# The filter stage of a four-layer image model, in sixteen units of 32 channel pairs with three buffers in place of eight of 64 with two

### Which function is being tuned?

```python
a = jnp.pad(denumerator, ((0, 0), (0, 0), (1, 0), (1, 0)), constant_values=1.0)
b = jnp.pad(numerators, ((0, 0), (0, 0), (0, 0), (1, 0), (1, 0)), constant_values=0.0)
H_truncated = jnp.fft.rfft2(b, s=(l1, l2)) / jnp.fft.rfft2(a, s=(l1, l2))
h_truncated = jnp.fft.irfft2(H_truncated, s=(l1, l2))
H = jnp.fft.rfft2(h_truncated, s=(2 * l1, 2 * l2))
H_full = h0 + H[0]
X = jnp.fft.rfft2(x, s=(2 * l1, 2 * l2), axes=(-3, -2))
Y = jnp.einsum('...hwi,ijhw->...hwj', X, H_full)
y = jnp.fft.irfft2(Y, s=(2 * l1, 2 * l2), axes=(-3, -2))
...
x = x + _L0_conv_ref(_gn(x), ...)     # uses such a filter
x = x + _L1_conv_ref(_gn(x), ...)     # patch mixer
x = x + _L2_conv_ref(_gn(x), ...)     # 3 x 3 convolution
x = x + _L3_conv_ref(_gn(x), ...)     # uses such a filter
```

### Which lines change?

A unit is 32 channel pairs instead of 64, and there are sixteen. The width of a block in frequencies is doubled (8 in place of 4), so that an elementwise operation keeps its size, and a unit has 9 blocks, not 18. A unit's first transform still has 17 matmuls, of 64 columns each instead of 128. The intermediates between the engines (`den`, `sq`, `mag`, `rec`, `straight`, `crossed`) have three buffers instead of two. The table `taps_q` is reordered for it, and the loops of each engine run over sixteen units.

```diff
-    QUARTERS, PAIRS = 8, 64
-    NB, OCTETS, CHUNKS = 18, 9, 8
-    CHUNK_AT = {4: 0, 5: 1, 6: 2, 7: 3, 12: 4, 13: 5, 14: 6, 17: 7}
-    LAG_GROUPS = {1: range(0, 3), 2: range(3, 6), 3: range(6, 8), 9: range(8, 11), 10: range(11, 14), 11: range(14, 16)}
-    SLOT_UNITS = {4: range(0, 3), 5: range(3, 6), 6: range(6, 9), 7: range(9, 12), 8: range(12, 16), 12: range(16, 19),
-                  13: range(19, 22), 14: range(22, 25), 15: range(25, 28), 16: range(28, 30), 17: range(30, 32)}
+    UNITS, PAIRS = 16, 32
+    NB, SETS, CHUNKS, DEEP = 9, 5, 4, 3
+    CHUNK_AT = {4: 0, 5: 1, 6: 2, 8: 3}
+    LAG_GROUPS = {1: range(0, 3), 2: range(3, 6), 3: range(6, 8)}
+    SLOT_UNITS = {4: range(0, 3), 5: range(3, 6), 6: range(6, 9), 7: range(9, 12), 8: range(12, 16)}
...
-        den = sb("den", [128, 2, 4, 2, PAIRS])
-        sq = sb("sq", [128, 2, 4, 2, PAIRS])
-        mag = sb("mag", [128, 2, 4, PAIRS])
-        rec = sb("rec", [128, 2, 4, PAIRS])
-        straight = sb("straight", [128, 2, 4, 2, PAIRS])
-        crossed = sb("crossed", [128, 2, 4, 2, PAIRS])
+        den = sb("den", [128, DEEP, 8, 2, PAIRS])
+        sq = sb("sq", [128, DEEP, 8, 2, PAIRS])
+        mag = sb("mag", [128, DEEP, 8, PAIRS])
+        rec = sb("rec", [128, DEEP, 8, PAIRS])
+        straight = sb("straight", [128, DEEP, 8, 2, PAIRS])
+        crossed = sb("crossed", [128, DEEP, 8, 2, PAIRS])
...
-        ab = ps("ab", [128, 8, 2, 2, PAIRS])
+        ab = ps("ab", [128, 16, 2, 2, PAIRS])
...
-                mm = nc.tensor.matmul(mid(bank)[:, m], taps_q[:, b], taps_ab[:, q], start=True, stop=True)
+                mm = nc.tensor.matmul(chunk(bank)[:, m], taps_q[:, b], taps_ab[:, q], start=True, stop=True)
...
-                        mm = nc.tensor.matmul(ab[:, 2 * r:2 * r + 2, part], taps_p[32 * r:32 * r + 32, part],
-                                              rows[32 * r:32 * r + 32, 2 * octet:2 * octet + 2], start=True, stop=True)
+                        mm = nc.tensor.matmul(ab[:, 4 * r:4 * r + 4, part], taps_p[32 * r:32 * r + 32, part],
+                                              rows[32 * r:32 * r + 32, 4 * octet:4 * octet + 4], start=True, stop=True)
...
-                if not (isinstance(q, int) and n < 2):
-                    dve.wait_ge(quot_ready, n - 1)
+                if not (isinstance(q, int) and n < DEEP):
+                    dve.wait_ge(quot_ready, n + 1 - DEEP)
...
-                        out = spec[:, k, part, :, 4 * blk:4 * blk + 4].rearrange("p n f -> p f n") if blk < 16 else \
-                            nyq[:, part:part + 1, PAIRS // 2 * s:PAIRS // 2 * (s + 1)]
+                        out = spec[:, k, part, :, 8 * blk:8 * blk + 8].rearrange("p n f -> p f n") if blk < 8 else nyq[:, part:part + 1, :]
```

More of the change, by code:

```diff
@@ L48, in dft_tables @@
     for fw in range(FW + 1):
-        blk, r = (2 * (fw // 8) + fw % 2, fw % 8 // 2) if fw < FW else (16, 0)
+        blk, r = (4 * (fw // 16) + fw % 4, fw % 16 // 4) if fw < FW else (16, 0)
         for k in range(64):
@@ L156, in build_filters @@
         sb, ps, sem = allocators(nc, ctx, "f_")
-        taps_ab = sb("taps_ab", [65, QUARTERS, 2, PAIRS])
+        taps_ab = sb("taps_ab", [65, UNITS, 2, PAIRS])
         taps_q = sb("taps_q", [65, 17, 128])
@@ L176, in build_filters @@
         h0s = early[0:65, 896:1408].rearrange("p (y i j) -> p y i j", y=2, i=C)
-        h0_taps = early[0:65, 1408:1920].rearrange("p (q n) -> p q n", q=QUARTERS)
-        ab = ps("ab", [128, 8, 2, 2, PAIRS])
+        h0_taps = early[0:65, 1408:1920].rearrange("p (u n) -> p u n", u=UNITS)
+        ab = ps("ab", [128, 16, 2, 2, PAIRS])
         ring = [ps(f"ring{k}", [128, 512]) for k in range(4)]
@@ L193, in width, with turned_of, chunk @@
         def width(blk):
-            return 4 if blk < 16 else 1
-        def kept(blk):
-            return slice(0, PAIRS if blk < 16 else PAIRS // 2)
+            return 8 if blk < 8 else 1
         def blocks_of(c):
-            return range(2 * c, 2 * c + 2 if c < CHUNKS - 1 else 17)
+            return range(4 * c, 4 * c + 4 if c < CHUNKS - 1 else 17)
+        def turned_of(bank):
+            return ring[bank][0:64, 0:128]
+        def chunk(bank):
+            return ring[bank][:].rearrange("p (m n) -> p m n", m=8)
         def mid(bank):
@@ L206, in far, with slot_bank @@
             return ring[bank][:].rearrange("p (g j c) -> p g j c", g=GROUPS, j=2)
-        def slot_bank(u):
-            return (u % KB + 2) % LAST
+        def slot_bank(kb):
+            return (kb + 2) % LAST
         def of_ab(blk, part, which):
             h = blk % 2
-            columns = slice(0, PAIRS) if blk < 16 else slice(PAIRS // 2 * h, PAIRS // 2 * (h + 1))
-            return ab[:, 4 * h:4 * h + width(blk), part, which, columns]
+            return ab[:, 8 * h:8 * h + width(blk), part, which]
         @block.sync
@@ L231, in _, with store, step @@
             sp.dma_start(taps_p[:], const["taps_p"].rearrange("k (o n) -> k o n", o=2)).then_inc(taps_in, 16)
-            def store(q, jp, piece):
+            def store(pair, jp, piece):
                 if piece == 0:
-                    sp.wait_ge(far_out, q * 2 * KB + KB * (jp + 1))
+                    sp.wait_ge(far_out, KB * (2 * pair + jp + 1))
                 at = slice(GROUPS // PIECES * piece, GROUPS // PIECES * (piece + 1))
-                sp.dma_start(scratch["filters"][at, :, q, jp].rearrange("g p n -> p g n"),
+                sp.dma_start(scratch["filters"][at, :, pair, jp].rearrange("g p n -> p g n"),
                              stage[:, jp, at].rearrange("p g m k s -> p g (m k s)")).then_inc(stored[jp], 16)
[L241 to L254, removed]
+            def step(pair, jp):
+                for blk in range(1, NB):
+                    sp.wait_ge(ab_ready, SETS * (2 * pair + jp) + blk // 2 + 1)
+                    store(pair - 1, jp, blk - 1)
+            with sp.Fori(1, UNITS // 2) as pair:
+                step(pair, 0)
+                step(pair, 1)
+            for jp in range(2):
                 for piece in range(PIECES):
-                    store(q, jp, piece)
+                    store(UNITS // 2 - 1, jp, piece)
             for jp in range(2):
-                sp.wait_ge(stored[jp], 16 * PIECES * QUARTERS)
+                sp.wait_ge(stored[jp], 16 * PIECES * UNITS // 2)
         def first_axis(q, c, bank):
             for m, b in enumerate(blocks_of(c)):
-                mm = nc.tensor.matmul(mid(bank)[:, m], taps_q[:, b], taps_ab[:, q], start=True, stop=True)
+                mm = nc.tensor.matmul(chunk(bank)[:, m], taps_q[:, b], taps_ab[:, q], start=True, stop=True)
             mm.then_inc(chunk_ready, 1)
@@ L271, in second_axis @@
             for part in range(2):
-                if octet < 8:
+                if octet < SETS - 1:
                     for r in range(4):
-                        mm = nc.tensor.matmul(ab[:, 2 * r:2 * r + 2, part], taps_p[32 * r:32 * r + 32, part],
-                                              rows[32 * r:32 * r + 32, 2 * octet:2 * octet + 2], start=True, stop=True)
-                else:
[L277 to L280, removed]
+                        mm = nc.tensor.matmul(ab[:, 4 * r:4 * r + 4, part], taps_p[32 * r:32 * r + 32, part],
+                                              rows[32 * r:32 * r + 32, 4 * octet:4 * octet + 4], start=True, stop=True)
+                else:
+                    mm = nc.tensor.matmul(ab[:, 0, part], taps_p[0:32, part], rows[0:32, 16], start=True, stop=True)
@@ L281, in second_axis @@
             mm.then_inc(ab_ready, 1)
         def lag_tile(half, g):
[L285 to L296, removed]
+            return lags[:, half, g // 4, :, 4 * (g % 4):4 * (g % 4) + 4, :].rearrange("p k i l -> p i k l")
@@ L297, in to_lags @@
+        def to_lags(q, k, g, chunks_before):
+            if g < LAST:
+                if not (isinstance(q, int) and q == 0):
+                    nc.tensor.wait_ge(far_out, q * KB + g - 2)
+            elif g > LAST:
+                nc.tensor.wait_ge(lags_low, q * 8 + g - 3)
+            elif chunks_before:
+                nc.tensor.wait_ge(rows_ready, (q + 2) * CHUNKS)
             else:
-                nc.tensor.wait_ge(lags_low, q * 16 + 8 * half)
+                nc.tensor.wait_ge(lags_low, q * 8)
@@ L308, in to_lags, with to_slots @@
             mm.then_inc(mid_ready, 1)
-        def to_slots(q, u):
-            kb = u % KB
+        def to_slots(q, kb):
             if kb == 0:
-                nc.tensor.wait_ge(lags_low, q * 16 + u // 2 + 8)
+                nc.tensor.wait_ge(lags_low, q * 8 + 8)
             if kb >= LAST:
-                nc.tensor.wait_ge(far_out, q * 2 * KB + u - 2)
-            to = far(slot_bank(u))
+                nc.tensor.wait_ge(far_out, q * KB + kb - 2)
+            to = far(slot_bank(kb))
             for j in range(2):
@@ L330, in _ @@
                     pe.wait_ge(turned_out, t - 1)
```

(130 more changed lines are left out.)

### Where does the old version spend its time?

How to read it: one execution, slowest core, us unless ns; L and a number is a source line. 1 busy time by engine, 2 the same in 40 slices (tenths; PEclk the granted TensorE clock), 3 DMA queues, 4 the chain that set the end, 5 groups by cost and what they waited for, 6 DMA issues and landing times. The chain is left out here.

```text
span 3662.4 us, 90426 instructions
## 1 busy us (share of the span) xinstructions
PE 3278.0 (90%) x39560; PEld 2702.0 (74%) x39560; DVE 1547.4 (42%) x1872; ACT 1712.5 (47%) x1763; POOL 1340.9 (37%) x1002
## 2 busy tenths in 40 slices
PE   4999998669999779999999999999989978699997
PEld 3888888559998756666678776676678754499997
DVE  6777776311110243344764544443674454201111
ACT  2566655345655144444554544444454421455550
POOL 6777775046655011222370000221270000366660
PEclk9999999889999889999999999999999988899998
DMA  0233333587776532121133331221222353877675
GB/s 17 71 116 117 116 105 128 185 204 182 180 181 159 134 114 92 47 92 69 69 104 98 109 127 46 92 70 69 76 86 64 96 147 40 213 186 182 178 185 149
DMA packets 259208, 429.68 MB, mean 117 GB/s; under 512 B 27479, under 2 KB 105817, under 8 KB 257369
## 3 DMA queue, kind: packets, MB, share of 16 engines
q1 hardware_dynamic: 247050, 402.99, 39.5%
q10 hardware_dynamic: 11792, 21.12, 1.6%
HBM read 306.59 MB, written 114.29 MB: 115 GB/s over the span
## 5 line engine op out<-in xcount | busy, mean ns | idle before, releaser
L138 PE MATMUL m_bank<-xn,w 128*128 128x512 f32 x1536 | 619.5, 403 | 30.5 <-DVE m_store L1531 11.7
L759 PE MATMUL c_acc<-c_shifted,c_filt 128*32 128x176 f32 (+8 forms) x16384 | 573.9, 295 | 78.1 <-DVE c_filt L823 50.8
L759 PEld LDWEIGHTS c_acc<-c_shifted,c_filt 128*32 128x32 f32 x16384 | 559.7, 165 | 89.8 <-issue 86.1
L140 PE MATMUL m_bank<-xn,w 128*128 128x512 f32 x1536 | 603.2, 393 | 0.0
L139 PE MATMUL m_bank<-xn,w 128*128 128x512 f32 x1536 | 603.1, 393 | 0.0
L790 POOL TENSOR_TENSOR c_filt<-c_filt 64x2048 f32<-64x2048 f32 x64 | 357.8, 5591 | 609.9 <-DMA c_filt<-filters_dram 609.9
L129 ACT ACTIVATE w<-raw_weights 128x2048 fp32r<-128x2048 f32 x96 | 373.0, 3887 | 100.9 <-PE m_bank L140 100.9
L138 PEld LDWEIGHTS m_bank<-xn,w 128*128 128x128 f32 x1536 | 291.4, 190 | 171.3 <-issue 74.2
L133 DVE TENSOR_TENSOR w<-raw_weights,w 128x2048 fp32r<-128x2048 f32 x86 | 334.3, 3887 | 158.8 <-ACT w L129 158.8
L140 PEld LDWEIGHTS m_bank<-xn,w 128*128 128x128 f32 x1536 | 291.1, 189 | 63.0
L139 PEld LDWEIGHTS m_bank<-xn,w 128*128 128x128 f32 x1536 | 291.8, 190 | 60.2 <-issue 2.5
(11 more groups left out here) (176 smaller groups left out, 6558.3 us busy)
## 6 DMA issues: line engine op xcount, KB each, us to landing
c_shifted<-spectrum_dram SPq DMA_DIRECT2D x256, 270.0 KB, 4.1
filters_dram<-f_stage SPq DMA_DIRECT2D x128, 512.0 KB, 3.9
c_filt<-filters_dram SPq DMA_DIRECT2D x256, 256.0 KB, 5.0
raw_weights<-in_L_conv_Wq SPq DMA_DIRECT2D x16, 2048.0 KB, 8.0
raw_weights<-in_L_conv_Wk SPq DMA_DIRECT2D x16, 2048.0 KB, 8.1
raw_weights<-in_L_conv_Wv SPq DMA_DIRECT2D x16, 2048.0 KB, 8.1
m_qf<-in_L_conv_Wout SPq DMA_DIRECT2D x128, 256.0 KB, 3.9
spectrum_dram<-s_rows SPq DMA_DIRECT2D x128, 136.0 KB, 2.4
```

Source lines behind the costliest of these rows:

```text
L138: pe.matmul(out, w[0], x[0], start=first, stop=False)
L140: return pe.matmul(out, w[1], x[0], start=False, stop=last)
L759: mm = nc.tensor.matmul(acc[k % 2][phase][32 * s:32 * s + 32, 0:B, LAGS * kb:HALF], filt[:, k, phase, :, :, 4 * kb + s].rearrange("p j c - ...
```

### What were the times without the change?

| | before |
|---|---|
| median of three runs, us | 3656.94 (3644.88 to 3675.76) |
| span of the profiled execution, us | 3662.4 |
| TensorE busy, whole span | 90% |
| VectorE / ScalarE / GpSimd busy, whole span | 42% / 47% / 37% |
| first start of the first transform | 14.4 us |
| TensorE idle after the filter stage | from 680 to 700 us |

### What happened to the run time?

About level: a run takes 0.49% less time than it did.

| | before | after |
|---|---|---|
| median of 20 runs each, us | 3657.16 | 3639.39 |
| ratio after to before, 95% interval | | 0.9951 (0.9931 to 0.9970) |
| span of the profiled execution, us | 3662.4 | 3641.6 |
| first unit's spectrum closed, us | 93.6 | 55.1 |
| last unit's spectrum closed, us | 617.4 | 627.2 |

The kernel is 17.8 us faster, half a per cent. The ratios in this document compare undisturbed runs with undisturbed runs of the kernel before from the same set, so they can differ by up to 0.2% from the ratio of two medians. Between the two profiled executions the difference is 20.8 us, of which 16.4 us lie inside the filter stage and 4.4 us behind it. A unit's spectrum is closed when GpSimd has written its last piece; only then can TensorE turn the unit back.

What follows compares the result with a forecast made beforehand. TensorE was taken to bound the steady filter stage; 57 + 15 x 38.9 + 28 = 668 against 673 us, 5 gained of 3657. Forecast 3651 us, 3628 to 3680: 86% within 1%, 10% faster, 4% slower.

Steps and rivals of the forecast that it cites:

- The two short ends: Filter stage's start and finish: first spectrum closes near 57 instead of 93.6 us, turning back the last unit takes 28, not 56.
- base: Steady part before the third buffer's return: TensorE work 34.4 + 1.4, idle 3.05, closed-spectrum wait 0.65 us more per new unit.
- third buffer: Steady part: about gives back the 0.65 us per new unit added by waiting for the closed spectrum twice as often.
- period: Steady part of the filter stage: 38.9 us per new unit, where an old unit took 74.8 us.
- The first end: First unit's elementwise work, bound by GpSimd: half a unit with a third buffer takes about 35 us, closing near 57.
- The tail: Turning the last unit back, which runs alone at the filter stage's end: falls from 56 to 28 us.
- half-width matmuls: First transform, 17 matmuls per unit on half the columns: 4.0 us, between 2.6 and 5.2; 1.4 more per new unit.
- the bound of the steady part: Steady filter stage: TensorE busy 55.09 of 60 us, against GpSimd 47.71 and VectorE 44.61.
- TensorE's busy time: Steady part: 92% of 74.8, 68.7 us per old unit, so 34.4 + 1.4 for a new one.
- doubled border wait: Between units, the wait for the closed spectrum, 9.1 us over seven units, comes twice as often: 0.65 us per new unit.
- old idle time: TensorE's idle time in the steady part: 6.1 us per old unit, taken as 3.05 per new one.
- The strongest opposite case: Half-width matmuls cost as much as full ones, boundary wait doubles in full: period 40.7, end 695, time 3679 us; no separate chance.

### Why the forecast held, and which of its steps did not

The forecast was 3651 us, 3628 to 3680, no change by over 1%. The time is 3639.39 against 3657.16 us, a ratio of 0.9951 (0.9931 to 0.9970). Range and direction held; the gain, 17.8 us against 5 or 6 forecast, was sized too small. The two short ends were forecast rightly and for the right reason. That the steady part came near is luck: a base taken too dear and a third buffer worth three times its forecast ran against a cost that was left out.

The main cause of the gain is that the filter stage's two ends are short now. At the start a unit's elementwise work has no turning back to overlap with, and at the end the turning back of the last unit has no elementwise work beside it; both last half as long with half a unit. The first spectrum closes at 55 instead of 94 us and the last unit is turned back in 30 instead of 56 us, 65 us together. The work of half an old unit, 37.4 us at the old pace, moves into the steady part, which leaves 27; the new pace, 38.1 us for 32 pairs, takes 11 of them back, and 16.4 us stay at the stage's last matmul.

That pace is near the old one only because two large effects of the change nearly cancel, both shown by runs. The third buffer brings 31.2 us: with sixteen units and two buffers the last matmul started at 688.0 us, against 656.8 with three and 673.2 before, and the kernel took 1.0026 (0.9997 to 1.0055) of the time before. The turns of TensorE's loop, that is its jumps back, five where there had been one, take 31.9 us: with the loop written out the last matmul started at 624.9 us. The smaller unit with neither (two buffers, loop written out) had it at 660.4 us, 12.8 earlier than before.

Step by step, where the period is the time from one closed spectrum to the next:

- The first end was to fall from 94 to 57 us, since half a unit's elementwise work is bound by GpSimd: right, 55.1 us. About 4 us of that are the third buffer's (59.4 with two).
- The tail was to fall from 56 to 28 us: right, 29.6.
- The first transform's half-width matmuls were taken as 4.0 us a unit, between 2.6 and 5.2: right, 59.2 us over fourteen units, 4.2 each. A record fell from 0.153 to 0.124 us on half the columns, while its weight load kept its 0.19 us. The Trainium skill, page "TensorE: Matmul & The Clock Gate", sections "Back-to-back issue gap" and "LDWEIGHTS (loading the stationary operand)", says that the spacing is set by both, and that a load's time goes by its columns and not by its rows. The trace agrees with the second, with medians of 0.185 us for a load of 32 x 128 and 0.189 us for 128 x 128; with the first it fits that half the columns did not halve the record.
- TensorE was to be the bound of the steady part: in the main. With the first transform issued twice, 47.5 us more of TensorE's busy time made that part 29.3 us longer; the rest fell into idle time.
- TensorE's busy time was to be 35.8 us a unit: near, 533.9 over fifteen, 35.6. But 13.7 us of the 533.9 go with the turns and the lower clock behind them, which the forecast did not have; with the loop written out it is 34.7 a unit, and 35.4 with two buffers.
- The step that failed is the third buffer, taken as a return of 0.65 us a unit that just cancels a doubled border wait. Its price, run with TensorE's loop written out, is a period of 38.2 us with two buffers and 36.0 with three: 2.1 us a unit, three times as much. Of its 35.5 us over the stage 21 are idle time of the steady stretch, 11 busy time at a granted clock of 1.00 instead of 0.98, and 4 the first spectrum, less 1 in the tail.
- The part without the buffer was too dear as well: old idle time plus the border wait made 39.5 us, and 38.2 was measured.
- What the sum lacked is the turns of TensorE's loop. With the loop written out, and nothing else changed, the stage's last matmul came 31.9 us earlier, 2.1 us a unit. Nothing in the trace before priced them, as its one turn shows no stall, and the kernel of eight units with its loop written out was no faster (1.0036, 1.0012 to 1.0060).

So the period was forecast at 38.9 and came to 38.1 us: 1.4 too high in the base, 1.5 too little for the buffer, 2.1 missing for the turns. Over fifteen units that makes 11 of the 12 us by which the stage's last matmul, forecast at 668 us, was missed. The 4.4 us behind the stage were not forecast and have no shown cause; the same code took between 2984.8 and 3007.7 us in the kernels run here.

The strongest opposite case, 40.7 us and 3679, needed full-price matmuls and a doubled border wait. The wait for the closed spectrum stayed at 9 us in all over fifteen units instead of seven. The buffer is a good part of that: with two it is 19.1 us in the looped form. The turns hide another part, as they swallow the wait at five borders; with them gone it is 11.8 us with three buffers and 27.4 with two.

### What carries over to other kernels?

In a pipeline of engines over units, the first unit's fill and the last unit's drain come on top of the steady part. Here they were 94 and 56 us, and half a unit took 65 us off them. So try half the unit if the fixed work per unit is small, and price the fixed work from rows of the instructions that get narrower. Smaller units free buffer space; spending it on one more buffer between engines was worth twice the net gain of the stage here (31.2 against 16.4 us). When the number of units goes up, count the turns of each engine's loop too, and look for idle time without a releaser at the loop's first instructions: in sixteen units a turn cost 6 us, part of it as a lower clock afterwards, in eight units nothing.

### What was not expected of the hardware?

The one turn of the loop in the kernel before goes with three instruction packets more, like any other turn (314 against 311 packets), and costs nothing that can be seen. Why it doesn't stall is open. The length of the body doesn't explain it: sixteen units with a loop body over four of them, as many channel pairs as its body has, stalled at both turns. One difference stands in the traces: just ahead of that turn TensorE was already at its slower pace (0.31 us for a record of the line at which all five turns of sixteen units show 0.22). That this gives the fetch the time it needs wasn't tried. With the first transform issued twice, which puts more matmuls ahead of each turn, the idle time at the five turns fell from 20.9 to 8.8 us. That the fetch then overlaps with work already queued fits this, but is only argued.

The stages behind the filters, whose code is the same, don't take the same time in all these kernels. From the last filter matmul to the end of the profiled execution, and the busy and idle time of the convolutions' main matmul line together (16384 records in each), in us:

| kernel | TensorE's filter loop | behind the filters | convolution line |
|---|---|---|---|
| sixteen units, as changed | looped | 2984.8 | 646.2 |
| eight units, written out | straight | 2985.3 | 646.8 |
| sixteen, two buffers | looped | 2987.0 | 647.3 |
| eight units, before | looped | 2989.2 | 652.0 |
| sixteen, body over four units | looped | 2997.8 | 656.7 |
| sixteen, written out | straight | 3000.1 | 661.2 |
| sixteen, first transform twice | looped | 3000.6 | 669.1 |
| sixteen, two buffers, written out | straight | 3007.7 | 672.4 |

The two columns rise together, so most of the difference lies in the two convolutions. The two ends of the table (busy us, mean ns, then idle us before), as changed:

```profile
L754 PE MATMUL c_acc<-c_shifted,c_filt 128*32 128x192 f32 (+8 forms) x16384 | 574.8, 295 | 71.4 <-DVE c_filt L818 50.6
```

and with two buffers and the loop written out:

```profile
L757 PE MATMUL c_acc<-c_shifted,c_filt 128*32 128x160 f32 (+8 forms) x16384 | 585.0, 295 | 87.4 <-DVE c_filt L821 50.9
```

In the kernel with the loop written out this ate 15.3 of the 31.9 us won in the filter stage. It does not go by straight or looped code: a looped kernel has 3000.6 us and a straight one 2985.3. Each row is a single execution, and the cause wasn't tried. It is why times are compared here beside the start of the stage's last matmul.
